# The softplus sum on TensorE, its move on ScalarE and dt*u on VectorE, in the selective-scan stage

### What does this kernel compute?

```python
# seq: windows of 64 steps, 64 channels
xz = seq @ W_in; x, z = split(xz, 2)
x = silu(depthwise_conv(x) + conv_b)           # u in the kernel
dt, Bm, Cm = split(x @ W_xproj, [4, 20])
dt = softplus(dt @ W_dt + b_dt)
A = -exp(A_log)
# per step: h = exp(dt*A) * h + (dt*u) * B;  y = h . C
y = (scan(x, dt, A, Bm, Cm) + x * Dp) * silu(z)
out = y @ W_out
```

### What was edited?

TensorE adds `dtb` and `soft` into `ww` by two matmuls with the identity for each bank. VectorE multiplies that sum from PSUM by u into `soft`, ScalarE then copies the sum into `dtb`, and GpSimd makes neither. `dt` becomes one more entry of the `ww` order, between xp and z. ScalarE's Exp and Ln of the softplus move to two tiles (6 and 7); z, lgp and tok move from tiles 10, 12 and 14 to 12, 14 and 15, the residual from 14 to 15, and one product of GpSimd for the next unit from 13 to 14.

```diff
--- before.py
+++ after.py
@@ -684,11 +684,11 @@
             N = NP * SB
             HH = UNIT
 
-            START = ("xc", "var", "conv", "z", "pre", "xp")
-            EVEN = ("xc", "var", "conv", "pre", "xp", "z", "out")
-            ODD = ("xc2", "var2", "conv", "pre", "xp", "z", "lgp", "tok")
+            START = ("xc", "var", "conv", "z", "pre", "xp", "dt")
+            EVEN = ("xc", "var", "conv", "pre", "xp", "dt", "z", "out")
+            ODD = ("xc2", "var2", "conv", "pre", "xp", "dt", "z", "lgp", "tok")
             FINAL = ("out", "xc2", "var2", "lgp", "tok")
-            NEXT = ("conv", "pre", "xp", "z")
+            NEXT = ("conv", "pre", "xp", "dt", "z")
             FIRST_TURN = [(0, n) for n in EVEN if n != "out"] + [(1, n) for n in NEXT]
             TURN = [(0, n) for n in EVEN] + [(1, n) for n in ODD]
             LAST_TURN = [(0, n) for n in NEXT + ("out",)] + [(1, n) for n in ("xc2", "var2", "lgp", "tok")]
@@ -759,7 +759,7 @@
                 bt_in, ct_in = (sems(n, 2, 48) for n in ("btin", "ctin"))
                 made, moved = sem("made"), sem("moved")
                 sq_ready, rstd_ready, xn_ready, seq_ready = (sem(n) for n in ("sq", "rstd", "xn", "seq"))
-                abs_ready, e_ready, l_ready, dt_ready, dtu_ready = (sem(n) for n in ("abs", "e", "l", "dt", "dtu"))
+                abs_ready, e_ready, l_ready, dtu_ready = (sem(n) for n in ("abs", "e", "l", "dtu"))
                 skip_ready, yz_ready, gate_ready = (sem(n) for n in ("skip", "yz", "gate"))
                 a_done, h_done = (sem(n, 2 * TILES) for n in ("a", "h"))
                 b_done, hc_done = sem("b", TILES - 8), sem("hc", TILES)
@@ -841,8 +841,8 @@
                         def store_rows(par):
                             sp.dma_start(rows_d[par, :, :], rows[par][0:2 * NS, :]).then_inc(rows_stored[par], 16)
 
-                        def store_dt(par, o):
-                            sp.wait_ge(dt_ready, o)
+                        def store_dt(par, c):
+                            sp.wait_ge(moved, c + 2)
                             sp.dma_start(dt_d[par, :, :], dtb[:]).then_inc(dt_stored[par], 16)
 
                         def store_dtu(par, o):
@@ -874,10 +874,10 @@
                             sp.wait_ge(hc_done, tile_no(i, 3, it))
                             load_ct(2, i)
                             if more:
-                                store_dt(par, o)
                                 sp.wait_ge(moved, spot(i, "xp", it, kind) + 2)
                                 store_rows(par)
                                 store_dtu(par, o)
+                                store_dt(par, spot(i, "dt", it, kind))
                             sp.wait_ge(hc_done, tile_no(i, 7, it))
                             load_ct(3, i)
                             if more:
@@ -913,10 +913,10 @@
                         sp.wait_ge(made, START.index("xc") + 2)
                         sp.dma_start(xt[:], x2[:, TB:2 * TB]).then_inc(x_loaded, 16)
                         shift_seq(1)
-                        store_dt(0, 2)
                         sp.wait_ge(moved, START.index("xp") + 2)
                         store_rows(0)
                         store_dtu(0, 2)
+                        store_dt(0, START.index("dt"))
                         sp.wait_ge(rows_stored[0], 16)
                         load_bt(0, 0)
                         load_bt(1, 0)
@@ -940,13 +940,6 @@
 
                     @block.gpsimd
                     def _(pool):
-                        def products(j, o):
-
-                            pool.wait_ge(l_ready, o)
-                            nc.gpsimd.tensor_tensor(dtb[:], dtb[:], soft[:], ALU.add).then_inc(dt_ready, 1)
-                            pool.wait_ge(dt_ready, o)
-                            nc.gpsimd.tensor_tensor(soft[:], dtb[:], u[j][:], ALU.mult).then_inc(dtu_ready, 1)
-
                         def norm(c, o):
                             pool.wait_ge(rstd_ready, o + 1)
                             pool.wait_ge(moved, c + 2)
@@ -985,14 +978,12 @@
                             for t in range(UNIT):
                                 if t in (3, 7):
                                     inputs(i, 2 + t // 4, it)
-                                if t in (13, 15) and more:
+                                if t in (14, 15) and more:
                                     inputs(1 - i, t // 15, it + i)
                                 if t % 4 == 0:
                                     pool.wait_ge(ct_in[t // 4 % 2], it * 64 + (32 * i + 16 * (t // 8)))
                                 pool.wait_ge(h_done, half_no(i, t, 1, it))
                                 nc.gpsimd.tensor_tensor(hh[t][:], hh[t][:], ct[t // 4 % 2][:], ALU.mult).then_inc(hc_done, 1)
-                                if t == 6 and more:
-                                    products(1 - i, unit_no(i, it) + 1)
                                 if t == 4 and i == 0 and kind != LAST:
                                     norm(spot(0, "xc", it, kind), it + 1)
                                 if t == 4 and i == 1 and kind != FIRST:
@@ -1005,7 +996,6 @@
                         pool.wait_ge(pads_zero, 2)
                         norm(START.index("xc"), 1)
                         sequences(None, 1, None)
-                        products(0, 2)
                         inputs(0, 0, 1)
                         inputs(0, 1, 1)
                         turns(unit)(pool)
@@ -1026,11 +1016,18 @@
                             a(soft[:], ww[:, 0:TB], ACT.Abs, bias=dt_bias[:]).then_inc(abs_ready, 1)
                             a(dtb[:], ww[:, 0:TB], ACT.Relu, bias=dt_bias[:]).then_inc(moved, 1)
 
-                        def softplus_end(o):
+                        def softplus_exp(o):
                             act.wait_ge(abs_ready, o)
                             a(soft[:], soft[:], ACT.Exp, scale=-1.0).then_inc(e_ready, 1)
+
+                        def softplus_ln(o):
                             act.wait_ge(e_ready, o)
                             a(soft[:], soft[:], ACT.Ln, bias=one_col[:]).then_inc(l_ready, 1)
+
+                        def dt_move(c, o):
+
+                            act.wait_ge(dtu_ready, o)
+                            move(c, dtb[:])
 
                         def norm_start(c, o):
 
@@ -1098,19 +1095,23 @@
                                     act.wait_ge(dtu_stored[i], 16 * it + 16 * i)
                                     softplus_start(spot(i, "pre", it, kind))
                                 if t == 6 and more:
-                                    softplus_end(o + 1)
+                                    softplus_exp(o + 1)
+                                if t == 7 and more:
+                                    softplus_ln(o + 1)
                                 if t == 8 and more:
 
                                     act.wait_ge(bt_spread, row_no(i, 0, it) - 1)
                                     act.wait_ge(rows_stored[1 - i], 16 * it)
                                     move(spot(i, "xp", it, kind), rows[1 - i][:], rows=4 * NS)
                                 if t == 10 and more:
+                                    dt_move(spot(i, "dt", it, kind), o + 1)
+                                if t == 12 and more:
                                     act.wait_ge(yz_ready, o - 1)
                                     move(spot(i, "z", it, kind), gate[1 - i][:])
-                                if t == 12 and finals:
+                                if t == 14 and finals:
                                     act.wait_ge(lg_stored, 16 * (it - 1))
                                     move(spot(1, "lgp", it, kind), lg[:], ACT.Identity, rows=2 * EC, bias=b_gate[:])
-                                if t == 14 and finals:
+                                if t == 15 and finals:
                                     act.wait_ge(tok_stored, 32 * (it - 1))
                                     move(spot(1, "tok", it, kind), tok[:])
 
@@ -1121,8 +1122,10 @@
                         nc.scalar.preload_act_table_set("natural_log_exp_and_others")
                         move(START.index("z"), gate[0][:])
                         softplus_start(START.index("pre"))
-                        softplus_end(2)
+                        softplus_exp(2)
+                        softplus_ln(2)
                         move(START.index("xp"), rows[0][:], rows=4 * NS)
+                        dt_move(START.index("dt"), 2)
                         act.wait_ge(aa_zero, 1)
                         turns(unit)(act)
                         final_start(spot_final("xc2"), N)
@@ -1171,6 +1174,10 @@
                             dve.wait_ge(gate_ready, o)
                             v.tensor_tensor(yz[j][:], yy[:, 0:TB], gate[j][:], ALU.mult).then_inc(yz_ready, 1)
 
+                        def dt_input(c, j, o):
+                            dve.wait_ge(made, c + 2)
```

(21 more changed lines are left out.)

### Where does the old version spend its time?

How to read it: one execution, slowest core, us unless ns; L and a number is a source line. 1 busy time by engine, 2 the same in 40 slices (tenths; PEclk the granted TensorE clock), 3 DMA queues, 4 the chain that set the end, 5 groups by cost and what they waited for, 6 DMA issues and landing times. The chain is left out here.

```text
span 8928.1 us, 102642 instructions
## 1 busy us (share of the span) xinstructions
PE 6533.7 (73%) x30290; PEld 2736.7 (31%) x30290; DVE 6685.3 (75%) x7811; ACT 4407.7 (49%) x5988; POOL 5535.3 (62%) x2731
## 2 busy tenths in 40 slices
PE   6888888888887666767676767776666766776555
PEld 3444444444443222222222222222222222222133
DVE  3555555555553999999999999999999999999633
ACT  1222222222222666666666667666666666666400
POOL 0000000000001999999999999999999999999700
PEclk8888888888887788887888888788888887788766
DMA  0000000000001555555555555555555555555553
GB/s 17 20 20 18 18 20 20 18 18 18 20 20 49 178 206 183 206 189 201 189 201 193 197 195 194 197 193 199 189 201 188 205 186 205 185 206 184 161 150 131
DMA packets 494003, 1202.18 MB, mean 135 GB/s; under 512 B 166501, under 2 KB 168713, under 8 KB 493705
## 3 DMA queue, kind: packets, MB, share of 16 engines
q1 hardware_dynamic: 493449, 1201.14, 39.2%
q0 software_dynamic: 512, 0.53, 0.0%
HBM read 943.43 MB, written 231.21 MB: 132 GB/s over the span
## 5 line engine op out<-in xcount | busy, mean ns | idle before, releaser
L1156 DVE TENSOR_TENSOR_SCAN b_h<-b_a,b_h 128x448 f32<-128x448 f32 x3584 | 3671.8, 1070 | 293.0 <-POOL b_h L981 145.2
L993 POOL TENSOR_TENSOR b_h<-b_h,b_ct 128x896 f32<-128x896 f32 x1792 | 3691.5, 2090 | 24.6 <-DVE b_h L1156 17.2
L1084 ACT ACTIVATE b_a<-b_dts,decay 128x441 f32<-128x441 f32 x3584 | 2226.6, 629 | 1583.6 <-DVE b_h L1156 1565.0
L1243 PE MATMUL b_b<-b_rows,spread_b 16*128 16x512 f32 (+1 forms) x1792 | 696.8, 785 | 1492.7 <-DVE b_h L1146 1491.7
L1004 POOL MEMSET b_seq<- 128x938 f32 x2 | 1.7, 882 | 2775.5 <-POOLq L768 2775.5
L1146 DVE TENSOR_TENSOR b_h<-b_dus,b_b 128x896 f32<-128x896 f32 x1344 | 1428.4, 1063 | 74.6 <-DMA b_dus<-d_dtu 71.5
L472 DVE TENSOR_TENSOR a_xg<-a_xn,a_pb 128x784 f32<-128x784 f32 x512 | 495.8, 968 | 632.7 <-PE a_pb L586 632.7
L1251 PE MATMUL b_y<-b_h,fold 128*32 128x512 f32 (+1 forms) x7168 | 956.8, 660 | 7.0 <-POOL b_h L993 7.0
L981 POOL TENSOR_TENSOR b_h<-b_dus,b_bt 128x896 f32<-128x896 f32 x448 | 936.1, 2090 | 10.7 <-DMA b_dus<-d_dtu 10.7
L595 PE MATMUL a_pa<-a_xg,w_exp 128*128 128x512 f32 (+1 forms) x2048 | 928.3, 581 | 0.0
L1243 PEld LDWEIGHTS b_b<-b_rows,spread_b 16*128 16x128 f32 x1792 | 167.0, 227 | 1761.4 <-DVE b_h L1146 1759.2
(11 more groups left out here) (209 smaller groups left out, 8870.8 us busy)
## 6 DMA issues: line engine op xcount, KB each, us to landing
b_bt<-d_rows SPq DMA_DIRECT2D x448, 448.0 KB, 6.0
b_ct<-d_rows SPq DMA_DIRECT2D x448, 448.0 KB, 3.7
b_dts<-d_dt SPq DMA_DIRECT2D x448, 448.0 KB, 6.0
b_dus<-d_dtu SPq DMA_DIRECT2D x448, 448.0 KB, 5.8
d_dt<-b_dt SPq DMA_DIRECT2D x112, 448.0 KB, 2.6
d_dtu<-b_soft SPq DMA_DIRECT2D x112, 448.0 KB, 2.5
b_seq<-b_seq SPq DMA_DIRECT2D x112, 234.0 KB, 3.4
a_x<-in_x SPq DMA_DIRECT2D x64, 392.0 KB, 3.1
```

The costliest lines, as they stand in the source:

```text
L993: nc.gpsimd.tensor_tensor(hh[t][:], hh[t][:], ct[t // 4 % 2][:], ALU.mult).then_inc(hc_done, 1)
L1084: a(steps(bank(aa, k)), steps(half(dts[t % 4], k)), ACT.Exp, scale=decay[:, t % 4, t // 4:t // 4 + 1]).then_inc(a_done, 1)
L1156: v.tensor_tensor_scan(half(hh[t], k), bank(aa, k), half(hh[t], k), 0.0, ALU.mult, ALU.add).then_inc(h_done, 1)
L1243: last = mm(bb[:, lo:hi], spread_b[q, row, :], rows[i][q, lo:hi], start=True, stop=True)
```

### How long did it take before?

| | |
|---|---|
| median of 3 runs | 8931.17 us (8925.04 to 8936.1) |
| profiled execution, its own time | 8929.87 us |
| its span | 8928.1 us |
| busy, whole span | PE 73%, DVE 75%, ACT 49%, POOL 62% |
| units in the middle stage (stores of `d_dt`) | 112 |

### Faster or slower?

The edit hardly moved the run time (-0.3%).

The changed kernel takes 8908.01 us (median of 18 runs, 8871.74 to 8941.3) against 8933.24 us for the kernel before (18 runs, 8923.68 to 8941.27): a ratio of 0.997 with a 95% interval of 0.996 to 0.998. It is faster by 25 us, where the sum of the forecast had 117 us; the stated range ended at 8895 us. The profiled execution took 8912.52 us, with a span of 8910.6 us.

What follows compares the result with a forecast made beforehand. The prediction took GpSimd to pace the middle stage, VectorE close behind. Per 1,000 us it summed 29.9 + 17.6 - 21 - 5 = 21.5 us less, 117 us over about 5,450 us, giving 8812 us, range 8725 to 8895.

Steps and rivals of the forecast that it cites:

- GpSimd paced the kernel before and VectorE came next: Middle stage: GpSimd sets the pace, busy 4974.66 of 5,000 us; VectorE, at 4587.85 us, is the close next limit.
- VectorE's wait for GpSimd's input product: Before VectorE's scans: its idle time waiting for GpSimd, 29.9 us in 1,000 us of the middle stage, was expected to vanish.
- VectorE's wait for ScalarE at tile 7: Before one scan per unit: splitting Exp and Ln over two tiles removes 0.88 us, about 17.6 us in 1,000.
- VectorE's new product: VectorE's added multiply from PSUM: lasts 1084 ns like its sibling, so 20 add about 21 us in 1,000.
- VectorE's wait for the fold: Before the gate product: VectorE's 21.0 us of waiting for TensorE's fold in 1,000 us was expected to stay.
- new waits: Around tok, moved one tile later, just before the next unit's first result: 5 us added in 1,000.
- The rival: VectorE already paces; its waits move to the one-PSUM-buffer chain, and 112 products cost 121 us: 9052 us; slower 0.10.

### Why was the prediction wrong?

The forecast was 8812 us, a gain of 117 us; 25 us were measured. The direction held; the sum missed by what VectorE still waited for GpSimd and by the size of the new waits.

That GpSimd paced the kernel before and VectorE came next was right. GpSimd was busy 4974.66 of 5,000 us of the middle stage, and VectorE, at 4587.85 us, left little room behind it. With GpSimd's two softplus products cut to one column and nothing added, the kernel before took 8739.33 instead of 8930.2 us, 191 us less. The Trainium skill, "Perfetto Trace Analysis", section "Identifying the Most-Contended Engine", says to optimize the engine with the highest occupancy first; the trace agrees.

**Main cause.** The relief was real, and the change spent most of it on the next engine. VectorE's new product reads PSUM and lasts 1071 ns, once a unit; cut to one column, it took 104 us off the time of VectorE's instructions, and the changed kernel fell from 8908.01 to 8766.79 us, by 141 us. The second charge was the place of one GpSimd product: put back from tile 14 to tile 13, with all else as changed, the kernel took 8843.15 us, 65 us less. The two overlap: with both edits it took 8780.63 us. The 41 us from there to 8739.33 us were not traced to one cause.

The forecast had paid for the product; its miss lies in the terms of the waits.

The sum, term by term, over the whole stage (the forecast's figures for 1,000 us times 5.45; the measured ones from the traces before and after):

| term | forecast, us | measured, us |
|---|---|---|
| VectorE's wait for GpSimd's input product | -163 | 145.2 to 61.4: -84 |
| VectorE's wait for ScalarE at tile 7 | -96 | 97.9 to 0: -98 |
| VectorE's new product | +114 | +104 (busy time, 5017.99 to 5122.12) |
| VectorE's wait for the fold | 0 | 139.7 to 142.7: +3 |
| new waits | +27 | +73 |
| other waits of before (tiles 3 and 5, loads) | 0 | -12 |
| sum | -117 | -14 (the spans differ by 17.5) |

- *VectorE's wait for GpSimd's input product will vanish.* This step failed, and is the larger part of the miss. GpSimd got 8% of idle time, and VectorE still waited 61.4 us for it, at the first scan of nearly every second unit. The step took idle time of GpSimd for readiness of its product. The diff moved that product behind one more product by C (2.09 us), and the scan missed it by 61.4 / 53 = 1.16 us each time; back at tile 13 the wait was zero. VectorE's new product had a part in it: with that product cut to one column and GpSimd's still at tile 14, the wait was 23.3 us. The term was also too large from the start: its 1,000 us held 29.9 us of this wait, while the whole stage before held 145.2 us and not 163.
- *The split of Exp and Ln removes the 0.88 us at tile 7.* This was right in the trace (97.9 us to none), but it is worth less than it measures: with Exp and Ln together again the changed kernel took 8955.64 us, 48 us more and not 98.
- *The new product costs what its sibling costs, about 21 us in 1,000.* The size was right: 1071 ns against the sibling's 1084 ns, and in the changed kernel the product hid in no wait. GpSimd gave up 4.2 us a unit (2102 and 2076 ns) and VectorE took on 1.07 us. The Trainium skill, "GPSIMD Engine Reference", section "3.1 Elementwise — side-by-side cycle accounting", says that GpSimd takes about twice VectorE's time for such an operation; the trace agrees.
- *5 us in 1,000 go to new waits.* This was too small by a factor of nearly three, 73 us in the stage against 27. Of these, 40.6 us wait for ScalarE at tile 1 (counted by tile in VectorE's order of time), 17.3 us for TensorE's spread of B, 15.6 us for TensorE's sum. The forecast named the place, tok (TensorE's transposes, which ScalarE takes out of the PSUM buffer) moved to the last tile just ahead of the next unit's first result, and did not work out the size from a row. One such case in the changed kernel, in order of time (start, duration, instruction, idle before it):

```profile
3484.26 0.90 ACT L1011 ACTIVATE b_tok<-b_w 128x896 f32<-128x896 f32 x1
...
3485.06 1.23 ACT L1081 ACTIVATE b_a<-b_dts,decay 128x441 f32<-128x441 f32 x2
...
3486.03 3.11 PE L1214 MATMUL b_w<-b_x,center 128*128 128x512 f32 x4
...
3489.18 0.92 ACT L1036 ACTIVATE b_sq<-b_w 128x896 f32<-128x896 f32 x1 [2.89 <-PE b_w L1214]
...
3489.99 0.91 ACT L1037 ACTIVATE b_xc<-b_w 128x896 f32<-128x896 f32 x1
...
3490.79 1.19 ACT L1081 ACTIVATE b_a<-b_dts,decay 128x441 f32<-128x441 f32 x2
...
3491.46 2.07 DVE L1159 TENSOR_TENSOR_SCAN b_h<-b_a,b_h 128x448 f32<-128x448 f32 x2 [1.17 <-ACT b_a L1081]
```

ScalarE takes tok out of the one PSUM buffer, TensorE fills it anew with the center product of the next norm (3.11 us), ScalarE waits 2.89 us for that and reads it twice, and the decay for the next scan comes 1.17 us late. All 40.6 us and all 17.3 us stand in units where TensorE made that product at a granted clock of 0.50 to 0.56 (last section).

- *The rival: all 112 products are paid in full, for 9052 us.* It had the payment right and the rest wrong: the waits fell by 116 us, a little more than the 104 us that the products added.

### What carries over to other kernels?

Work taken off the pacing engine is worth only what the next engine has free: cut it to one column first, with nothing added, and compare that gain (191 us here) with the time of what will be put on the next engine (104 us here). Their difference, 87 us, is no forecast yet: 25 us were left, since the moved steps brought waits of their own. When an engine is relieved, look at when its products are due as well as at its idle time: GpSimd was idle 8% and still late, and one product moved by one tile cost 65 us. Savings do not add: VectorE's product cut (141 us) and GpSimd's product put back (65 us) came to 127 us together.

### What did the runs show that was not expected?

TensorE's granted clock made the same stretch of work differ by nearly a factor of two within one run of the changed kernel, and VectorE's waits go with it. Two stretches with tok's transposes, the spread of B and the center product, and one with the convolution (start:end, length, busy us of PE, PEld, DVE, ACT and POOL, granted clock, DMA):

```profile
3482.00:3489.10 7.10, 6.76 (x19) 3.06 (x19) 6.48 (x7) 3.52 (x6) 7.10 (x5) 0.52 0.96 310
5062.00:5066.70 4.70, 3.77 (x19) 1.76 (x20) 4.70 (x6) 3.27 (x6) 4.70 (x4) 1.00 0.91 295
5025.60:5031.80 6.20, 6.20 (x13) 2.56 (x14) 5.52 (x6) 3.72 (x6) 6.20 (x4) 0.52 0.22 82
```

From the second and the third, TensorE's instruction and VectorE's that comes behind it (start, duration, instruction, idle before it):

```profile
5064.97 1.77 PE L1214 MATMUL b_w<-b_x,center 128*128 128x512 f32 x4 [0.83 <-ACT b_tok L1011]
...
5069.23 2.07 DVE L1159 TENSOR_TENSOR_SCAN b_h<-b_a,b_h 128x448 f32<-128x448 f32 x2
...
5025.60 6.23 PE L1222 MATMUL b_w<-b_seq,w_conv 128*128 128x512 f32 x8
...
5033.54 1.09 DVE L1175 TENSOR_TENSOR b_yz<-b_y,b_gate 128x896 f32<-128x896 f32 x1 [2.26 <-PE b_y L1270]
```

At a granted clock of 1.00, the 2.4 GHz level, the 19 matmuls of the first kind were busy 3.77 us; at 0.52, near the 1.2 GHz level, 6.76 us. TensorE had stood idle until ScalarE had taken lg, 2.62 us ahead of the stretch at 0.52 and 1.27 us ahead of the one at 1.00. The scan behind the first stretch is the one that waited 1.17 us; the scan behind the second did not wait. The gate product behind the convolution, whose sum TensorE folds only after it, waited 2.26 us.

The whole trace of the changed kernel splits so. The center product took at most 1.77 us, at a granted clock of 1.00, in 23 units, and the scan of tile 1 waited for ScalarE in none of them. It took 3.10 to 3.36 us, at 0.50 to 0.56, in 31 units, and in 30 of them the scan waited, 40.6 us in all; the 17.3 us for the spread of B stand in the same 30. The convolution took 3.3 us, at 1.00, in 19 units, and the gate product waited for the fold in none of them. It took 4.6 to 6.3 us, at a mean of 0.52 to 0.70, in 91 units, and the gate product waited in all 91, 138.7 us together. So 197 of VectorE's 329 us of waits stand in units where TensorE's granted clock was below 1.00 in these instructions. In the kernel before, the fold's wait splits the same way (84 units with it at 0.52 to 0.71, 26 without it at 1.00), but there no scan of tile 1 waited for ScalarE, though the center product ran at 0.50 to 0.56 in 38 units; there tok is taken out one tile earlier. No run changed the clock by itself, so that it makes these waits is read from the order of the instructions and from this split.

The mean granted clock was 0.819 to 0.822 in the six longest of the 18 runs of the changed kernel and 0.821 to 0.825 in the six shortest. The clock may thus be why these runs spread over 70 us, and those of the kernel before over 18 us; that was not tried.
